# One PSUM operand for VectorE's steps, two normalisations on ScalarE, the decay's end and the rounding of the gated state on GpSimd

**Trace summary.** How to read it: one execution, slowest core, us unless ns; L and a number is a source line. 1 busy time by engine, 2 the same in 40 slices (tenths; PEclk the granted TensorE clock), 3 DMA queues, 4 the chain that set the end, 5 groups by cost and what they waited for, 6 DMA issues and landing times.

```text
span 179.6 us, 4001 instructions
## 1 busy us (share of the span) xinstructions
PE 155.6 (87%) x1528; PEld 143.8 (80%) x1528; DVE 130.3 (73%) x214; ACT 112.3 (63%) x258; POOL 85.1 (47%) x95
## 2 busy tenths in 40 slices
PE   7964599627996989999999999999999999999960
PEld 2764589626985869999979899978899799999950
DVE  3369978995599996696999968677726776436561
ACT  3596439865799999975766647968875325114400
POOL 1259956999687564240628413242521314302701
PEclk9999669995899999999999999999999999999996
DMA  5999820022300001000002000000001000100011
GB/s 183 327 409 407 314 58 0 0 58 81 100 2 4 0 5 58 4 0 0 4 2 58 4 0 5 0 0 4 0 0 62 2 4 0 58 4 0 0 58 58
DMA packets 5138, 10.47 MB, mean 58 GB/s; under 512 B 640, under 2 KB 1664, under 8 KB 5120
## 3 DMA queue, kind: packets, MB, share of 16 engines
q1 hardware_dynamic: 5120, 10.23, 16.5%
HBM read 9.18 MB, written 1.05 MB: 57 GB/s over the span
## 4 chain that ended last, share of the span: by engine, by line
PE 65%; DVE 19%; issue 5%; ACT 3%; DMA 3%; SPq 1%; POOLq 0%; DVEq 0%; POOL 0%
PE banks L379 40%; PE banks L463 6%; PE banks L523 6%; DVE hid L731 5%; PE banks L450 3%; DMA prob<-wv 3%; PE banks L529 3%; PE banks L485 3%; DVE res L771 2%; DVE neg_top L800 2%; ACT numer L631 2%; DVE gat L739 2%; DVE mix L748 1%; DVE hid L727 1%; PE banks L495 1%
## 5 line engine op out<-in xcount | busy, mean ns | idle before, releaser
L951 POOL TENSOR_TENSOR g_lo<-gu,g_hi 128x512 fp32r<-128x512 f32 x15 | 19.8, 1324 | 40.4 <-ACT g_hi L673 40.3
L631 ACT ACTIVATE numer<-banks,neg_top 128x256 f32<-128x256 f32 x64 | 29.4, 484 | 6.7 <-DVE neg_top L800 6.7
L832 DVE SCALAR_TENSOR_TENSOR gu<-gu,banks 128x512 f32<-128x512 f32 x16 | 10.9, 684 | 17.4 <-ACT gu L665 17.3
L665 ACT ACTIVATE gu<-banks 128x512 f32<-128x512 f32 x16 | 9.6, 601 | 21.9 <-PE banks L379 21.7
L800 DVE TENSOR_REDUCE neg_top<-banks 128x4 f32<-128x1024 f32 x16 | 19.0, 1218 | 5.6 <-PE banks L450 5.5
L731 DVE TENSOR_TENSOR_SCAN hid<-dec,hid 128x256 f32<-128x256 f32 x16 | 20.3, 1308 | 0.3
L642 ACT ACTIVATE prob<-banks 128x1024 f32<-128x1024 f32 x16 | 16.2, 1022 | 4.7 <-PE banks L463 4.7
L379 PE MATMUL banks<-low_lo,w_high_hi 128*128 128x256 f32 x32 | 10.4, 326 | 9.2 <-DVE low_lo L716 9.2
L463 PE MATMUL banks<-ident,numer 128*128 128x128 f32 x128 | 16.0, 273 | 1.8 <-ACT numer L631 1.8
L523 PE MATMUL banks<-w_down_hi,g_hi 128*128 128x256 f32 x64 | 16.0, 285 | 0.0
L463 PEld LDWEIGHTS banks<-ident,numer 128*128 128x128 f32 x128 | 14.2, 140 | 2.0 <-issue 2.0
(11 more groups left out here) (111 smaller groups left out, 479.7 us busy)
## 6 DMA issues: line engine op xcount, KB each, us to landing
prob<-w_ffn SPq DMA_DIRECT2D x4, 512.0 KB, 8.0
res<-xT SPq DMA_DIRECT2D x4, 256.0 KB, 5.8
ctx_raw<-ctx SPq DMA_DIRECT2D x4, 256.0 KB, 5.2
numer<-w_ffn SPq DMA_DIRECT2D x2, 512.0 KB, 7.9
res<-x SPq DMA_DIRECT2D x4, 256.0 KB, 5.9
ctx_t<-ctxT SPq DMA_DIRECT2D x4, 256.0 KB, 3.1
...
```

The costliest lines, as they stand in the source:

```text
L631: ins = nc.scalar.activation(numer[:, n % 2, 2 * h + c, :], place["scores", b, i][:, 2 * h + c, :], ACT.Exp, bias=neg_top[:, 2 * i + h, c: ...
L832: nc.vector.scalar_tensor_tensor(out=v, in0=v, scalar=1.0, in1=ps[:, 0:2, :], op0=ALU.add, op1=ALU.mult).then_inc(gate_done, 1)
L951: nc.gpsimd.tensor_tensor(g[1][:, 2 * i:2 * i + 2, :], gu[:, n % 2, :].rearrange("p (k t) -> p k t", k=2), g[0][:, 2 * i:2 * i + 2, :], AL ...
```

**Old kernel.**

| | us |
|---|---|
| median of 3 runs | 181.44 (180.5 to 182.04) |
| the profiled execution | 181.35 |
| its span, first to last instruction | 179.6 |
| PE busy | 155.6 (87%), granted clock 0.952 of full |
| DVE busy | 130.3 (73%) |
| ACT busy | 112.3 (63%) |
| POOL busy | 85.1 (47%) |

**Computes.**

```
# stage 1: gated linear recurrence, 512 hidden channels
q = silu(x @ Wq1 @ Wq2);  v = x @ Wv
f = sigmoid(x @ Wk1 @ Wk2);  a = exp(log_sigmoid(f));  k = 1 - a
h[t] = a[t] * h[t-1] + k[t] * v[t]                    # scan over the tokens
out = q * h;  out *= rsqrt(mean(out*out) + 1e-6);  out *= norm_w
x = layernorm(x + out @ Wo)
# stage 2: attention over channels, 8 heads, q = x, k = v = ctx
x = layernorm(x + xattn(x, ctx, ctx))
# stage 3: feed-forward, 1024 hidden
x = layernorm(x + (silu(x @ w_gate.T) * (x @ w_up.T)) @ w_down.T)
```

**Modification.**

- `recur` writes (a-1)*v back into the PSUM bank of the value projection, and the scan reads it there; `silu` keeps the gate in the bank of the query projection, and the product with the state reads it there. The residuals of the three stages are summed in the banks of `mixed`, `context` and `down`; the statistics read them there, and the normalisation moves them to `res`. So VectorE's steps have one operand in PSUM where they had two in SBUF, and these banks are released later (`freed_by`).
- `norm1` and `norm2` are applied by ScalarE as rstd*x + shift; GpSimd makes shift = -mean*rstd in two more small instructions. `norm3` stays on VectorE.
- The last of the three decay instructions goes from ScalarE to GpSimd, and so does the rounding of the gated state (`o_hi`).
- PLAN and BANKS are new for all engines.

```diff
-    "sp.w_v": [[2.7]],
-    "sp.w_o": [[3.7]],
+    "sp.w_o": [[2.2]],
+    "sp.w_v": [[3.2]],
...
-        freed_by = {"value": [kv_done], "decay": [tan1], "query": [silu_done], "scores": [exp_done],
-                    "turn_exp": [prob_kept], "hidden": [g_done], "down": [added[2]], "low": [low_lo],
-                    "squares": [sq_turned], "mixed": [added[0]], "inverse": [inv_spread], "context": [weighed],
+        freed_by = {"value": [state_done], "decay": [tan1], "query": [out_done], "scores": [exp_done],
+                    "turn_exp": [prob_kept], "hidden": [g_done], "down": [normed[2]], "low": [low_lo],
+                    "squares": [sq_turned], "mixed": [normed[0]], "inverse": [inv_spread], "context": [normed[1]],
...
-                nc.scalar.activation(dec[:, cs, :], dec[:, cs, :], ACT.Copy, bias=0.5, scale=0.5).then_inc(a_done, 1)
...
-                nc.scalar.activation(o[0][:, cs, :], mix[:, cs, :], ACT.Copy).then_inc(o_hi, 1)
...
+            def norm_apply(n, b, tile):
+
+                act.wait_ge(shift_turned[n], b + 1)
+                for t in range(TT):
+                    ins = nc.scalar.activation(res[:, b, t, :], tile[:, t, :], ACT.Identity, bias=shift[:, n, t:t + 1],
+                                               scale=rstd[:, n, t:t + 1])
+                ins.then_inc(normed[n], 1)
...
-                nc.vector.scalar_tensor_tensor(out=hid[:, cs, :], in0=dec[:, cs, :], scalar=1.0, in1=place["value", b, i][:, :, :],
+                nc.vector.scalar_tensor_tensor(out=kv[:, :, :], in0=dec[:, cs, :], scalar=1.0, in1=kv[:, :, :],
                                                op0=ALU.subtract, op1=ALU.mult).then_inc(kv_done, 1)
...
-                    nc.vector.tensor_tensor_scan(hid[:, cc, :], dec[:, cc, :], hid[:, cc, :], 0.0, ALU.mult,
-                                                 ALU.subtract).then_inc(state_done, 1)
+                    ins = nc.vector.tensor_tensor_scan(hid[:, cc, :], dec[:, cc, :], kv[:, k, :], 0.0, ALU.mult,
+                                                       ALU.subtract)
...
-                nc.vector.tensor_tensor(mix[:, cs, :], gat[:, cs, :], hid[:, cs, :], ALU.mult).then_inc(out_done, 1)
+                nc.vector.tensor_tensor(mix[:, cs, :], gated[:, :, :], hid[:, cs, :], ALU.mult).then_inc(out_done, 1)
...
+                same(o[0][:, cs, :], mix[:, cs, :]).then_inc(o_hi, 1)
...
+            def decay(b, i):
+
+                cs = slice(half(i)[0], half(i)[-1] + 1)
+                pool.wait_ge(tan2, 2 * b + i + 1)
+                nc.gpsimd.tensor_scalar(dec[:, cs, :], dec[:, cs, :], 0.5, 0.5, ALU.mult, ALU.add).then_inc(a_done, 1)
...
+                if n < 2:
+                    pool.wait_ge(rstd_done[n], b + 1)
+                    nc.gpsimd.tensor_tensor(shift[:, n, :], mv[:, n, :, 0], rstd[:, n, :], ALU.mult).then_inc(shift_done[n], 1)
+                    pool.wait_ge(shift_done[n], b + 1)
+                    nc.gpsimd.tensor_scalar(shift[:, n, :], shift[:, n, :], -1.0, 0.0, ALU.mult, ALU.add).then_inc(shift_turned[n], 1)
```

More of the change, by code:

```diff
@@ L68 @@
[L68 to L93, removed]
+    "sp.xt": [[1.2], [3.7], [7.2], [7.7]],
@@ L120 @@
[L120 to L124 removed]
+    "dve.low": [[7.01, 11.35], [17.49, 24.47], [33.41, 34.53], [52.01, 67.84]],
+    "dve.w_high": [[7.44, 12.87]],
+    "dve.w_v": [[10.13]],
@@ new lines @@
+    "dve.weigh": [[57.28], [86.29], [112.64], [135.53]],
+    "dve.x2": [[64.92], [95.73], [122.4], [145.15]],
+    "dve.gate": [[70.44, 73.16, 79.03, 82.39], [101.29, 106.02, 108.74, 115.4], [127.04, 131.34, 133.97, 139.05], [149.87, 152.0, 154.83, 157.67]],
+    "dve.down": [[91.1], [120.41], [145.84], [162.65]],
+    "dve.norm3": [[96.42], [124.32], [148.97], [165.78]],
+    "dve.g": [[], [], [], [None, None, None, 159.89]],
+    "pool.wo": [[7.24]],
+    "pool.decay": [[12.54, 17.14], [21.13, 26.13], [45.39, 46.04], [58.25, 67.43]],
@@ L125 @@
+    "pool.g": [[76.52, 79.87, 83.05, 86.39], [103.51, 110.02, 111.34, 117.62], [129.97, 134.63, 139.94, 141.27], [152.66, 155.49, 158.32]],
+    "pool.norm3": [[93.16], [122.46], [147.9], [164.71]],
 }
 BANKS = {
[L129 to L135 removed]
@@ L136 @@
-    "turn_exp": [[4, 2, 2, 6], [2, 4, 2, 2], [6, 6, 0, 6], [0, 2, 0, 6]],
-    "inverse": [[4], [1], [6], [4]],
-    "context": [[1], [0], [7], [5]],
-    "turn_x": [[6], [4], [5], [4]],
-    "hidden": [[6, 4, 6, 4], [4, 6, 4, 4], [2, 6, 4, 2], [2, 6, 2, 4]],
-    "down": [[1], [4], [5], [2]],
+    "low": [[0, 1], [0, 3], [4, 0], [7, 0]],
+    "decay": [[2, 0], [5, 0], [6, 1], [3, 3]],
+    "query": [[2, 4], [3, 2], [1, 2], [1, 1]],
+    "value": [[3, 1], [2, 1], [7, 0], [0, 0]],
+    "squares": [[4], [0], [3], [5]],
@@ L142 @@
+    "mixed": [[5], [6], [1], [2]],
+    "scores": [[4, 2, 2, 4], [6, 4, 2, 4], [2, 6, 0, 6], [6, 4, 2, 4]],
+    "turn_exp": [[4, 0, 4, 0], [6, 4, 4, 2], [6, 2, 4, 6], [6, 6, 2, 4]],
+    "inverse": [[0], [1], [0], [0]],
+    "context": [[2], [0], [1], [1]],
+    "turn_x": [[2], [5], [1], [1]],
+    "hidden": [[6, 0, 6, 4], [4, 0, 2, 2], [6, 0, 6, 4], [4, 6, 0, 6]],
+    "down": [[4], [0], [0], [0]],
 }
```

167 lines of the change are left out of this document (89 added, 78 removed).

**Effect.** The edit saved 3.6% of the run time.

The changed kernel takes 174.44 us (median of 4 runs, 173.77 to 175.34), beside 180.97 (4 runs, 180.28 to 182.04) for the kernel before, measured beside it: a ratio of 0.964, 95% interval 0.957 to 0.971. The forecast was 174.6. The profiled execution took 174.15 us, with a span of 172.4; that of before took 181.35.

A forecast was written before the change was run, and what follows sets the result against it. TensorE bounds 77.49 to 173.5 us; before that it waits for VectorE, which GpSimd holds up. Profiled 181.35 minus 9.2 (start) plus 2.4 (TensorE's stage) gives 174.6 us; range 171 to 180.

The forecast's parts named there:

- Part 1, the start: From the start to the first scores: scores at 36.0 us instead of 45.17, 9.2 us saved.
- most comes from recurrences and gates that no longer stretch: In the start: most of the 9.2 us saved comes from four recurrences and three gates on VectorE.
- the new place of the output weights: In the start: output weights issued fifth instead of seventh, letting GpSimd start at 7.8 instead of 10.73 us.
- The clock at 20: TensorE's first wait in the start shrinks to under 1 us, so its low clock at 20.2 goes.
- the second restart: TensorE idle 29.8 to 34.4; in the range's upper end, low clock there makes 5 us of work 2.5 longer.
- Part 2, the stretch behind the scores: First scores to first feed-forward product: left at 32.3 us, with that product at 68.3.
- it stays the tightest: Behind the first scores: ScalarE stays the tightest engine, with changes of -2.6, +3.0, -1.0 and +1.3 us.
- Part 3 and tail: TensorE's stage grows 2.4 us from 96.0 to 98.4, ending at 166.7; the tail stays 6.1 us.
- The scan was not held: Rival, 12 in 100: GpSimd still holds scans with one PSUM operand; four recurrences cost +5.2 us, giving 179.8.
- a bank that a normalisation had to release: Rival, 10 in 100: the third residual's bank is released too late for next hidden products; 3 us, giving 177.6.
- more is gained: Rival, 10 in 100: VectorE's saving shortens the second stage to ScalarE's work alone, 29.5 us, giving 171.8.
- The rival on GpSimd: Rival, 13 in 100: GpSimd's row from 7.8 to 54.4 becomes the bound, ending 5.6 us later, 180.2.

The follow-up runs named there:

- the experiment with the extra load: The changed kernel plus two 128x512 subtractions on GpSimd that nobody waits for, behind the first scores: 176.89 us, ratio 0.980.
- the one with the pieces: The changed kernel with two of the twelve weight splits on VectorE instead of GpSimd: 175.23 us, ratio 0.973.

**Why the prediction was right, and where it was not.**

**Part 1, the start.** Right in its sum (36.0, measured 36.61) and nearly step by step: GpSimd started on the output weights at 7.37 (7.8), the first decay was done at 14.7 (14.7), the recurrence at 16.7 (16.7), the second gated state at 24.8 (25.2), the statistics at 29.2 (29.4), x_h_lo at 34.9 (35.3). Nearly all prices held: a pair of scans 1.27 (1.3), a write to PSUM 0.69 (0.67), the pair on ScalarE 1.03 (1.0), decay and rounding on GpSimd 0.62 (0.7), a subtraction 1.28 (1.3). I took the undisturbed ends throughout. For recurrences and gates that was right. Over the weight splits, which still have two operands in SBUF, the engines did hold each other: `w_o_lo` on GpSimd took 3.23 us (2.62 before), the first decay's end 1.07, and VectorE's `w_high_lo` 2.34 (0.68 before). That the first decay was still done at 14.7 is luck in part: GpSimd had started 0.4 us earlier than forecast.

Its sentence that most comes from recurrences and gates that no longer stretch is borne out more strongly than it was meant: with that edit alone the scores come at 37.27. The walk also made much of the new place of the output weights, 3 us earlier; the whole rest of the change together brings 0.7 there. One reason can be read: GpSimd now works while VectorE splits `w_v`, and `w_v_lo` took 1.82 us from 9.60, where before it took 1.23 from 9.66. TensorE's wait for it is 2.32 us, and was 1.36. This wait and the lower clock behind it (12.0 to 15.4) the prediction did not have. The clock at 20 stayed up, as said, and the second restart fell to 1.2 GHz, which stood only in the upper end of the forecast's range; its ten products of the decay projections from 34.17 to 36.6 start 0.21 us apart instead of 0.12, some 1 us in all, and the scores were 0.6 late.

**Part 2, the stretch behind the scores.** The step that failed is "it stays the tightest", of ScalarE, with its term. The sum had ScalarE at 28.8 - 2.6 + 3.0 - 1.0 + 1.3 = 29.5 us; it was busy 25.3. Two pairs of normalisations fell into the stretch and not three (2.1 us), and the rest of the decay work there fell by 0.7 where I had added 1.3. The five instructions that left took 3.1 us with them and not 2.6, and the exponentials and `low_hi` shrank by 0.8 together. With GpSimd at 25.1 and on the chain, the experiment with the extra load shows that GpSimd sets the stretch, and the one with the pieces that the margin is 0.6 us. The stretch came out at 30.87 instead of 32.3, which made up for the 0.6 above and the two small misses below. So the closeness of the total, 174.44 for 174.6, is partly luck: with the stretch as forecast it would have been some 175.9, by estimate (174.44 + 1.43). My time for GpSimd's last weight piece, 54.4, was right (54.68).

**Part 3 and tail.** Right: 98.54 for 98.4, at a granted clock of 1.00, with TensorE busy 97.5; the tail 6.38 for 6.1.

**The rivals.** The scan was not held; no product waited for a bank that a normalisation had to release; "more is gained" happened in part (1.4 of 2.8 us), but ScalarE's work is not what bounded it, as the experiments show; GpSimd's is. The rival on GpSimd had the right engine in one stretch and the wrong sign of its prices: apart from the few at the very start, its instructions got shorter. The products with one operand in a bank took 0.692 us, the one from SBUF alone 0.69: for them, reading from a bank costs nothing that can be seen (for the normalising pair it does, see the last section). By the table in "VectorE: DVE Perf Modes" of the Trainium skill, section "The TRN2 errata", each would have taken 0.065 us more, an estimate from its cycle counts; the rows do not agree with it.

**What the sum could not tell.** It was right for the whole and blind to the parts. I gave the moves to ScalarE and GpSimd and the new order their terms, and did not see that all of them together would bring nothing over the PSUM operand: 174.12 without them, 174.44 with them. That needed the runs.
